# Another order of the five queues for the last four tiles, and one wait of SyncE ahead of the last stores

## The edit

The lists of SP, POOL, ACT, DVE and PE after the loop are put in another order: `scores` of the last three tiles come earlier among PE's projections, `load_r(LAST)` earlier among SP's DMAs, and some feed forward steps later. The warm-up matmuls among them go from 66 to 47. SP also gets a wait until all four parts of the last P have landed, ahead of the stores of the last six tiles. No operation of the computation is added or taken away. The lists of SP, POOL and PE are shown whole; those of ACT and DVE are cut.

```diff
--- before.py
+++ after.py
@@ -304,33 +304,34 @@
         load_r(i + 3)
         if i >= 4:
             store(i - 4)
+    send_v(LAST - 3)
+    load_r(LAST)
     send_o(LAST - 4)
-    send_v(LAST - 3)
+    fetch_v(LAST - 3)
+    spread_K(LAST - 2)
     load_c(LAST)
     fetch_o(LAST - 4)
-    fetch_v(LAST - 3)
-    spread_K(LAST - 2)
+    spread_P(LAST - 3)
     send_v(LAST - 2)
-    load_r(LAST)
-    spread_P(LAST - 3)
     fetch_v(LAST - 2)
-    store(LAST - 7)
+    spread_K(LAST - 1)
     send_o(LAST - 3)
     send_v(LAST - 1)
-    spread_K(LAST - 1)
+    store(LAST - 7)
+    fetch_o(LAST - 3)
+    fetch_v(LAST - 1)
     spread_P(LAST - 2)
-    fetch_o(LAST - 3)
+    spread_K(LAST)
     send_o(LAST - 2)
+    spread_P(LAST - 1)
     fetch_o(LAST - 2)
-    spread_K(LAST)
-    fetch_v(LAST - 1)
-    spread_P(LAST - 1)
     send_v(LAST)
+    store(LAST - 6)
+    send_o(LAST - 1)
     fetch_v(LAST)
-    send_o(LAST - 1)
-    store(LAST - 6)
     fetch_o(LAST - 1)
     spread_P(LAST)
+    sp.wait_ge(pbd_in, 64 * NT)
     store(LAST - 5)
     store(LAST - 4)
     store(LAST - 3)
@@ -477,36 +478,36 @@
         low_x(i + 3)
         low_ctx(i + 3)
         residual2(i - 2)
+    residual(LAST - 4)
+    residual(LAST - 3)
     normalise_P(LAST - 3)
+    bias_Q(LAST - 2)
+    residual(LAST - 2)
+    block_scales(LAST - 5)
     bias_K(LAST - 1)
+    low_o(LAST - 4)
     low_ctx(LAST)
-    bias_Q(LAST - 2)
-    low_o(LAST - 4)
-    residual(LAST - 4)
-    block_scales(LAST - 5)
     normalise_P(LAST - 2)
+    low_x(LAST)
     bias_Q(LAST - 1)
     residual2(LAST - 5)
-    residual(LAST - 3)
-    residual(LAST - 2)
     bias_K(LAST)
-    low_x(LAST)
     low_o(LAST - 3)
     block_scales(LAST - 4)
     normalise_P(LAST - 1)
-    low_o(LAST - 2)
-    residual2(LAST - 4)
     bias_Q(LAST)
     residual(LAST - 1)
+    low_o(LAST - 2)
     block_scales(LAST - 3)
     normalise_P(LAST)
     low_o(LAST - 1)
-    residual(LAST)
+    residual2(LAST - 4)
     block_scales(LAST - 2)
     residual2(LAST - 3)
+    residual(LAST)
     residual2(LAST - 2)
+    block_scales(LAST - 1)
     residual2(LAST - 1)
-    block_scales(LAST - 1)
     residual2(LAST)
 
 
@@ -766,60 +767,60 @@
...
     newton2(LAST - 4)
-    clamp_low(LAST - 5)
-    high_x(LAST)
-    dequantised_T(LAST - 6)
-    keep_o(LAST - 2)
-    clamp_high(LAST - 5)
     high_o(LAST - 3)
     normalise2(LAST - 4)
-    newton1(LAST)
     exponential(LAST - 1)
+    keep_o(LAST - 2)
+    steps_of_y(LAST - 4)
+    mask(LAST)
+    clamp_low(LAST - 4)
+    dequantised_T(LAST - 6)
     normalise1(LAST)
+    clamp_high(LAST - 4)
+    newton2(LAST - 3)
+    keep_o(LAST - 1)
     high_o(LAST - 2)
-    steps_of_y(LAST - 4)
-    clamp_low(LAST - 4)
-    mask(LAST)
-    clamp_high(LAST - 4)
+    normalise2(LAST - 3)
     dequantised_T(LAST - 5)
-    keep_o(LAST - 1)
-    newton2(LAST - 3)
-    normalise2(LAST - 3)
     exponential(LAST)
-    dequantised_T(LAST - 4)
-    newton2(LAST - 2)
     high_o(LAST - 1)
-    normalise2(LAST - 2)
     spread_last_P()
...
@@ -1202,106 +1203,106 @@
         attended(i - 1)
+    ln2_stats(LAST - 5)
     scores_max(LAST - 3)
     less_max(LAST - 3)
+    ln1_var(LAST - 2)
+    ln1_stats(LAST - 1)
+    ln2_mean(LAST - 5)
     V_out(LAST - 2)
-    ln2_stats(LAST - 5)
-    ln2_mean(LAST - 5)
+    dequantise(LAST - 6)
+    ln2_var(LAST - 5)
     exp_sum(LAST - 3)
-    ln1_var(LAST - 2)
-    ln2_var(LAST - 5)
-    ln1_stats(LAST - 1)
+    over_sum(LAST - 3)
     ln1_mean(LAST - 1)
-    over_sum(LAST - 3)
+    ln1_stats(LAST)
+    ln1_var(LAST - 1)
+    Q_T(LAST - 2)
+    P_T(LAST - 3)
+    block_max(LAST - 5)
+    output(LAST - 7)
+    ln1_mean(LAST)
...
-    scaled(LAST - 4)
+    add_steps(LAST - 4)
+    subtract_steps(LAST - 4)
     attended(LAST - 3)
-    add_steps(LAST - 4)
     ln2_stats(LAST - 3)
-    subtract_steps(LAST - 4)
+    ln2_mean(LAST - 3)
+    ln2_var(LAST - 3)
     Q_T(LAST)
-    ln2_mean(LAST - 3)
-    attended(LAST - 2)
-    ln2_var(LAST - 3)
+    output(LAST - 6)
     dequantise(LAST - 4)
-    ln2_stats(LAST - 2)
     scores_max(LAST)
+    block_max(LAST - 3)
     less_max(LAST)
-    output(LAST - 5)
-    ln2_mean(LAST - 2)
-    block_max(LAST - 3)
-    ln2_var(LAST - 2)
     exp_sum(LAST)
     over_sum(LAST)
     over_scale(LAST - 3)
+    output(LAST - 5)
+    P_T(LAST)
     scaled(LAST - 3)
-    P_T(LAST)
-    block_max(LAST - 2)
-    output(LAST - 4)
+    attended(LAST - 2)
+    ln2_stats(LAST - 2)
     add_steps(LAST - 3)
+    ln2_mean(LAST - 2)
+    ln2_var(LAST - 2)
     subtract_steps(LAST - 3)
     attended(LAST - 1)
-    over_scale(LAST - 2)
+    ln2_stats(LAST - 1)
     last_heads_T()
-    scaled(LAST - 2)
-    ln2_stats(LAST - 1)
-    last_low_o()
+    block_max(LAST - 2)
     ln2_mean(LAST - 1)
     ln2_var(LAST - 1)
+    dequantise(LAST - 3)
+    last_low_o()
+    output(LAST - 4)
+    over_scale(LAST - 2)
+    scaled(LAST - 2)
+    block_max(LAST - 1)
     add_steps(LAST - 2)
...
@@ -1499,43 +1500,39 @@
     project_Q(LAST - 2)
     project_K(LAST - 1)
     feed_forward(LAST - 7)
-    project_V(LAST - 1)
     project_Q(LAST - 1)
     scores(LAST - 2)
+    project_V(LAST - 1)
     attend(LAST - 3)
     project_o(LAST - 4)
     project_K(LAST)
+    scores(LAST - 1)
     transpose_xdq(LAST - 6)
     project_V(LAST)
     attend(LAST - 2)
+    project_o(LAST - 3)
+    project_Q(LAST)
     feed_forward(LAST - 6)
-    scores(LAST - 1)
-    project_Q(LAST)
-    project_o(LAST - 3)
+    attend(LAST - 1)
     transpose_xdq(LAST - 5)
-    pe.wait_ge(Q_raw, NT)
-    warm(5, b_Q)
-    project_o(LAST - 2)
-    attend(LAST - 1)
     scores(LAST)
     feed_forward(LAST - 5)
-    warm(3, b_Q)
+    project_o(LAST - 2)
+    pe.wait_ge(Q_raw, NT)
+    warm(6, b_Q)
+    project_o(LAST - 1)
     transpose_xdq(LAST - 4)
+    attend(LAST)
+    warm(4, b_Q)
+    transpose_last_o()
+    feed_forward(LAST - 4)
+    project_o(LAST)
     warm(2, b_Q)
-    feed_forward(LAST - 4)
-    warm(12, b_Q)
-    project_o(LAST - 1)
-    attend(LAST)
-    warm(3, b_Q)
-    transpose_last_o()
+    transpose_xdq(LAST - 3)
+    feed_forward(LAST - 3)
+    warm(9, b_Q)
+    transpose_xdq(LAST - 2)
     warm(5, b_Q)
-    project_o(LAST)
-    transpose_xdq(LAST - 3)
-    warm(2, b_Q)
-    feed_forward(LAST - 3)
-    warm(11, b_Q)
-    transpose_xdq(LAST - 2)
-    warm(2, b_Q)
     feed_forward(LAST - 2)
     warm(12, b_Q)
     transpose_xdq(LAST - 1)
```

More of the change, by code:

```diff
@@ L768, in _ @@
                 clamp_high(i - 2)
-            high_ctx(LAST)
             exponential(LAST - 3)
@@ L774, in _ @@
             mask(LAST - 2)
+            normalise2(LAST - 5)
+            high_ctx(LAST)
             high_o(LAST - 4)
-            normalise2(LAST - 5)
+            high_x(LAST)
             newton1(LAST - 1)
             normalise1(LAST - 1)
+            exponential(LAST - 2)
+            steps_of_y(LAST - 5)
             keep_o(LAST - 3)
-            exponential(LAST - 2)
+            newton1(LAST)
+            clamp_low(LAST - 5)
             mask(LAST - 1)
-            steps_of_y(LAST - 5)
+            clamp_high(LAST - 5)
             newton2(LAST - 4)
-            clamp_low(LAST - 5)
-            high_x(LAST)
-            dequantised_T(LAST - 6)
-            keep_o(LAST - 2)
-            clamp_high(LAST - 5)
             high_o(LAST - 3)
             normalise2(LAST - 4)
-            newton1(LAST)
             exponential(LAST - 1)
+            keep_o(LAST - 2)
[3 more added lines that the diff above has]
+            dequantised_T(LAST - 6)
             normalise1(LAST)
+            clamp_high(LAST - 4)
+            newton2(LAST - 3)
+            keep_o(LAST - 1)
             high_o(LAST - 2)
-            steps_of_y(LAST - 4)
-            clamp_low(LAST - 4)
-            mask(LAST)
-            clamp_high(LAST - 4)
+            normalise2(LAST - 3)
             dequantised_T(LAST - 5)
-            keep_o(LAST - 1)
-            newton2(LAST - 3)
-            normalise2(LAST - 3)
             exponential(LAST)
-            dequantised_T(LAST - 4)
-            newton2(LAST - 2)
             high_o(LAST - 1)
-            normalise2(LAST - 2)
             spread_last_P()
             steps_of_y(LAST - 3)
+            newton2(LAST - 2)
             clamp_low(LAST - 3)
+            normalise2(LAST - 2)
+            dequantised_T(LAST - 4)
+            clamp_high(LAST - 3)
             high_last_o()
-            clamp_high(LAST - 3)
-            steps_of_y(LAST - 2)
             newton2(LAST - 1)
             normalise2(LAST - 1)
+            steps_of_y(LAST - 2)
             dequantised_T(LAST - 3)
@@ L820, in _ @@
             normalise2(LAST)
+            steps_of_y(LAST - 1)
             dequantised_T(LAST - 2)
-            steps_of_y(LAST - 1)
             clamp_low(LAST - 1)
@@ L1204, in _ @@
                 attended(i - 1)
+            ln2_stats(LAST - 5)
             scores_max(LAST - 3)
             less_max(LAST - 3)
+            ln1_var(LAST - 2)
+            ln1_stats(LAST - 1)
```

(80 more changed lines are left out.)

## The computation

```python
Q = (q @ Wq.T + bq).reshape(bs, sl, H, HD)          # q = layernorm(x), H = 16, HD = 32
K = (k @ Wk.T + bk).reshape(bs, sl, H, HD)          # k = v = context
V = (v @ Wv.T + bv).reshape(bs, sl, H, HD)
score = jnp.einsum('bshd,bsgd->bshg', Q, K)
weight = jax.nn.softmax(score, axis=-1)
attn = jnp.einsum('bshg,bsgd->bshd', weight, V).reshape(bs, sl, nf)
x = x + jnp.tanh(g_xattn[0]) * (attn @ Wo.T + bo)
xq, xs, _ = quantize_nvfp4(layernorm(x), x_tensor_scale)   # blocks of 16, fp4 values, fp8 scales
out = jnp.einsum('mbk,nbk->mn', xq * xs[..., None], wdq) * output_scale + bias
x = x + jnp.tanh(g_ffn[0]) * out
```

## The kernel as it stood

| | before |
|---|---|
| time, median of 3 runs | 521.43 us (520.8 to 521.97) |
| the profiled execution's own time | 521.49 us |
| its span | 519.7 us |
| PE busy | 493.8 us, 95% |
| DVE busy | 419.2 us, 81% |
| ACT busy | 342.2 us, 66% |
| POOL busy | 387.1 us, 74% |
| granted PE clock, mean | 0.999 |
| spread of P, from issue to landing, median of 126 | 2.0 us |
| store of one tile, from issue to landing, median of 32 | 3.4 us |
| PE busy in 415.00:437.50 (22.5 us) | 22.34 us |
| PE busy in 463.00:474.00 (11 us) | 9.57 us |
| PE busy in 486.00:496.00 (10 us) | 7.60 us |
| DVE busy in 474.00:486.00 (12 us) | 9.56 us |
| DVE busy in 486.00:496.00 (10 us) | 7.32 us |
| DVE busy in 496.00:508.00 (12 us) | 10.10 us |

### Profiler output for the unedited kernel

How to read it: one execution, slowest core, us unless ns; L and a number is a source line. 1 busy time by engine, 2 the same in 40 slices (tenths; PEclk the granted TensorE clock), 3 DMA queues, 4 the chain that set the end, 5 groups by cost and what they waited for, 6 DMA issues and landing times.

```text
span 519.7 us, 11507 instructions
## 1 busy us (share of the span) xinstructions
PE 493.8 (95%) x3931; PEld 363.5 (70%) x3961; DVE 419.2 (81%) x755; ACT 342.2 (66%) x859; POOL 387.1 (74%) x431
## 2 busy tenths in 40 slices
PE   7899999999999999999999999999999999989776
PEld 2677777777777777777777777777777777766442
DVE  1789998888988888888987888888888888678685
ACT  3567877667776666667776666667776665665573
POOL 7877888877777778877777778877777778586730
PEclk9999999999999999999999999999999999999999
DMA  7777466676667766676776656676676666845301
GB/s 268 253 219 210 146 164 176 164 185 161 184 189 197 193 178 174 164 185 171 184 191 188 188 174 176 162 203 171 169 193 188 185 174 164 195 127 123 124 20 62
DMA packets 124858, 90.18 MB, mean 174 GB/s; under 512 B 74624, under 2 KB 90496, under 8 KB 124800
## 3 DMA queue, kind: packets, MB, share of 16 engines
q1 hardware_dynamic: 124272, 89.31, 62.1%
q10 hardware_dynamic: 528, 0.13, 0.2%
HBM read 47.73 MB, written 24.90 MB: 140 GB/s over the span
## 4 chain that ended last, share of the span: by engine, by line
PE 73%; DVE 7%; DMA 6%; ACT 4%; issue 3%; POOL 3%; SPq 3%; ACTq 0%; DVEq 0%; POOLq 0%
PE bank L1323 20%; PE bank L1325 18%; PE bank L1324 18%; PE bank L1399 6%; PE bank L1386 5%; PE bank L1432 4%; DMA PBD<-PT 2%; DMA wraw<-in_L_xattn_Wq 2%; SPq L219 1%; PE bank L1317 1%; DMA v_scratch<-vN 1%; POOL oTl L411 1%; DMA o_scratch<-oS 1%; DVE WTl_q L844 1%; DVE QA L891 1%
## 5 line engine op out<-in xcount | busy, mean ns | idle before, releaser
L377 POOL TENSOR_TENSOR probs<-probs,srec 128x512 f32<-128x512 f32 x32 | 33.6, 1049 | 78.4 <-DVE srec L910 78.4
L932 DVE SCALAR_TENSOR_TENSOR R<-bank,tg,R 128x512 f32<-128x512 f32 x32 | 24.0, 749 | 42.6 <-PE bank L1325 42.5
L586 ACT ACTIVATE oS<-bank 128x512 f32<-128x512 f32 x31 | 18.5, 597 | 55.7 <-PE bank L1399 55.7
L1323 PE MATMUL bank<-WTh_q,xTh 128*128 128x512 f32 x128 | 53.8, 420 | 0.2 <-DVE WTl_q L844 0.2
L1323 PE MATMUL bank<-WTh_v,cTh 128*128 128x512 f32 x128 | 53.1, 415 | 0.1
L629 ACT ACTIVATE bank<-bank 128x512 f32<-128x512 f32 x32 | 18.6, 582 | 52.1 <-DVE bank L989 52.1
L1323 PE MATMUL bank<-WTh_o,oTh 128*128 128x512 f32 x128 | 50.5, 395 | 2.4 <-POOL oTl L411 1.9
L1323 PE MATMUL bank<-WTh_k,cTh 128*128 128x512 f32 x128 | 51.0, 398 | 1.2 <-DVE KA L885 1.2
L1324 PE MATMUL bank<-WTl_k,cTh 128*128 128x512 f32 x128 | 50.6, 395 | 0.0
L1324 PE MATMUL bank<-WTl_q,xTh 128*128 128x512 f32 x128 | 50.6, 395 | 0.0
L1325 PE MATMUL bank<-WTh_q,xTl 128*128 128x512 f32 x128 | 50.6, 395 | 0.0
(11 more groups left out here) (140 smaller groups left out, 1386.8 us busy)
## 6 DMA issues: line engine op xcount, KB each, us to landing
cin<-in_ctx SPq DMA_DIRECT2D x32, 256.0 KB, 3.0
xin<-in_x_T SPq DMA_DIRECT2D x32, 256.0 KB, 3.0
R<-in_x SPq DMA_DIRECT2D x32, 256.0 KB, 3.3
KBD<-KA SPq DMA_DIRECT2D x128, 64.0 KB, 2.3
v_scratch<-vN SPq DMA_DIRECT2D x32, 256.0 KB, 2.5
VV<-v_scratch SPq DMA_DIRECT2D x32, 256.0 KB, 4.4
out<-R SPq DMA_DIRECT2D x32, 256.0 KB, 3.4
PBD<-PT SPq DMA_DIRECT2D x126, 64.0 KB, 2.0
```

What stands on the lines that cost most here:

```text
L377: pool.tensor_tensor(groups(pr[:, :]), groups(pr[:, :]), srec[:, :].unsqueeze(2).to_broadcast([P, H, PAIR]), ALU.mult).then_inc(pn_ok, 1)
L1323: pe.matmul(bank[:, :], h_, WTh[i][:, k, :], start=(k == 0), stop=False)
```

## Expected

PE bounds the kernel up to the loop's end; from 463 us the last tile's way does. With attend(LAST) about 4.7 us earlier (3 and 1.7) and 1.2 given back, 3.5 us less: 521.4 to 517.9 us, range 514.0 to 521.6.

## Measured

The kernel now needs 1.3% less time.

The kernel after took 514.76 us (median of 4 runs, 514.36 to 515.32), against 521.7 us for the kernel before on the same chip. The ratio is 0.9869, with a 95% interval of 0.9855 to 0.9884: faster by 1.3%, or 6.9 us. The profiled execution took 515.05 us with a span of 513.2 us, which is 6.5 us less than before. Busy times hardly moved, so the gain is idle time that went.

What follows compares the result with a forecast made beforehand.

Steps and rivals of the forecast that it cites:

- PE is full up to the loop's end: Up to the loop's end PE bounds the kernel, and the change leaves that alone.
- the last tile's way: From 463 us: scores(LAST), softmax, spread of P, attend(LAST), output projection, quantisation and feed forward set the end.
- scores(LAST) 3 us earlier: PE's list after the loop: scores(LAST), at 479.07 before, was estimated to start 3 us earlier.
- The cost named against it: SP fetches V of LAST - 1 before spreading P of LAST - 2, so attend(LAST - 2) may come 1 us later.
- that second move: PE's list: project_o(LAST - 2) moves from ahead of scores(LAST) to behind it, priced at about 2.8 us.
- 1.7 us from the wait of SP: Landing of the last P, 4.24 us against a median of 2.0: holding SP's stores back was to gain 1.7 us.
- 1.2 us given back behind it: Tail behind attend(LAST), about 27 us: DVE's added steps behind the last heads' transpose were to cost 1.2 us.

## Looking back

### Why the prediction was right, and where it was not

Main cause. The time fell by 6.9 us because the attention of the last tiles runs earlier: DVE starts to turn the last tile's heads (`last_heads_T`) at 487.36 instead of 493.35, and the tail from there to the start of the last `output` is almost of fixed length (22.6 us in the new order, 23.1 in the old, in every variant). Attention runs earlier by places in the in-order lists, not by less work. With `scores(LAST - 1)` alone put back behind `attend(LAST - 2)` the kernel took 519.38 us, so 4.6 us were lost. With the last context's conversion put back ahead of an exponential that was ready, 518.56 us: 3.8 us. These sum to 8.4 us, more than the whole gain, so they overlap: either one alone makes `scores(LAST)` start near 478.5 instead of 474.77. In the first, 1.35 us of matmul time at a lower granted clock is part of the loss. Whether the two moves would bring the gain in the old order without the rest of the new one was not tried.

**What bounds the kernel.** The prediction said that PE is full up to the loop's end and that from 463 us on the last tile's way sets the end. That held: the differences of the two kernels begin behind the loop, and the tail moves with `attend(LAST)`. What it passed over is the stretch between the two, where one of the causes lies, a wait on ACT at 440.6 to 444.0 that is told below.

**scores(LAST) 3 us earlier.** The prediction gave two reasons: `scores(LAST - 1)` no longer stands behind `attend(LAST - 2)`, and `project_o(LAST - 2)` no longer stands ahead of `scores(LAST)`. Right in direction and undersized: 479.07 became 474.77, 4.3 us. The cost named against it, `attend(LAST - 2)` about 1 us later for the fetch of V ahead of the spread of its P, was there (463.76 became 464.60), though SP began that spread when it had before (459.73 and 459.82); its four issues took 3.45 us instead of 2.43. Both reasons were shown to matter. Putting `scores(LAST - 1)` back made `scores(LAST)` 3.9 us later; putting `project_o(LAST - 2)` back ahead of `scores(LAST)` made it 6.65 us later and the kernel 524.03 us. The prediction priced that second move at the projection's own length, 2.8 us. In that run PE also waited 2.87 us for POOL in front of it, and the granted clock fell to 0.50: the two projections ahead of `attend(LAST)` took 1.5 and 2.7 us longer, 4.2 of the 9.3 us lost. A third reason was missed altogether: ACT's wait of 3.41 us, from 440.6 to 444.0, for the last context, ahead of the exponential of LAST - 3 (ACT's timeline before):

```profile
443.99 0.63 ACT L534 ACTIVATE cTh<-cin 128x512 fp32r<-128x512 f32 x1 [3.41 <-DMA cin<-in_ctx]
444.52 0.61 ACT L580 ACTIVATE probs<-probs 128x512 f32<-128x512 f32 x1
```

PE was busy 10.65 of 11 us from 441 to 452, so a reading of PE alone passes over it. Taken out of the old order, together with DVE's wait of 0.96 us for the last R, it gave 2.3 us (518.98 us).

**1.7 us from the wait of SP.** This is the step that failed. The prediction put the 4.24 us landing of the last P down to the stores that start inside it, and counted 1.7 us for a wait that holds them back. With the wait alone added to the old order, no store was issued beside P and it still took 3.8 us; the kernel took 521.33 us against 521.26, no change. With the new order and no wait, a store started right behind SP's last issue (482.71), the last P landed in 2.2 us, and the kernel took 515.08 us. That two things overlap in a timeline did not make one the cause of the other. The way from `scores(LAST)` to `attend(LAST)` did get shorter by 1.8 us, nearly the number forecast, but that is luck: 1.6 of the 1.8 us lie ahead of the spread of P, from `scores(LAST)` to SP's issue of it. That took 8.20 to 8.22 us in the three kernels of the old order and 6.60 to 6.65 us in the five of the new one. Before, POOL worked on the block scales of LAST - 3 for 1.1 us while `normalise_P(LAST)` could have run; after, it is done with them first. This was read from the traces and no run isolates it. P also lands faster in the new order, with or without the wait, for a reason other than the stores, but only 0.2 us come of that: `attend(LAST)` now stands behind `project_o(LAST - 1)`, with P landed 1.9 us before it.

**1.2 us given back behind it.** The prediction charged this for steps that DVE's list now has behind the turn of the last heads (`output(LAST - 4)`, a block maximum, a reciprocal). The outcome had the other sign: from that turn to the last `output` it went from 23.09 to 22.62 us. The list of DVE did give something back, but 0.30 us and not 1.2: from the turn to the reciprocal of the last tile's scales it took 14.42 us before and 14.72 us after. Behind that, one other move gained 0.75 us. Before, `output(LAST - 2)` stood between `scaled(LAST)` and `dequantise(LAST - 1)` (DVE's timeline before, those two steps):

```profile
508.62 0.69 DVE L980 TENSOR_TENSOR bank<-bank,blk 128x512 f32<-128x512 f32 x1
...
509.97 0.69 DVE L996 SCALAR_TENSOR_TENSOR xdq<-bank,blk 128x512 bf16<-128x512 f32 x1
```

After, it stands ahead of both (the reciprocal, `output(LAST - 2)`, `scaled(LAST)`, `dequantise(LAST - 1)`):

```profile
502.08 0.34 DVE L977 RECIPROCAL blk<-blk 128x32 f32<-128x32 f32 x1
502.34 0.65 DVE L969 SCALAR_TENSOR_TENSOR R<-bank,oscale,R 128x512 f32<-128x512 f32 x1
502.91 0.69 DVE L981 TENSOR_TENSOR bank<-bank,blk 128x512 f32<-128x512 f32 x1
503.51 0.68 DVE L997 SCALAR_TENSOR_TENSOR xdq<-bank,blk 128x512 bf16<-128x512 f32 x1
```

From the reciprocal to `scaled(LAST)` it takes 0.83 us, as before (0.85 us, with a subtraction in between). From there to `dequantise(LAST - 1)` it took 1.35 us and now takes 0.60 us, and from `dequantise(LAST - 1)` to the last `output` 6.47 us in both. This account of the tail was read from the traces, and no run isolates the move.

**The sum.** 3.5 us less was forecast and 6.9 came: 517.9 us against 514.76 us, inside the range of 514.0 to 521.6. What made the forecast too small is, in the measured terms, 1.3 us on `scores(LAST)` and 1.7 us on the tail (0.47 gained where 1.2 were charged); the 1.7 us put on the wait were about right in number by luck and wrong in cause. The spans of the profiled executions differ by 6.5 us and the medians by 6.9.

### What to carry to other kernels

In an interleaved end of a pipeline, follow one late tile back through every engine's list, and look for an instruction that waits for its own input while a ready one of an earlier link stands behind it; the engine that bounds the stage may show hardly a gap at that time (0.35 us in 11 here) and pay later. Price a moved step by the wait that stands in front of it and by what that gap does to the clock, and not by its length alone: one projection of 2.9 us, put back where its input was not there yet, cost 9.3 us here, 4.2 of them in matmuls at the lower clock. Before a slow DMA is put down to its neighbour in the timeline, look for a run in which the neighbour is absent.

### What the runs showed of the hardware

**A landing of 2.2 or about 4 us for the same 64 KB.** In one profiled execution of each kernel, ACT's last part of P took 4.24, 3.75 and 3.83 us in the three kernels of the old order, with and without stores beside it, and 2.2 us in all five kernels of the new order, the one with a store beside it among them. The DMA view of the run with the wait alone, 487.3 to 491.1 us (busy tenths, GB/s, then queues with packets, MB and share of 16 engines):

```profile
DMA  0000008949936995992100000010101001000000
...
q8 instruction: 1, 0.02, 2.1%
```

Nearly all bytes had moved by the middle of the stretch, and then hardly anything went. In that stretch lies one packet of an instruction queue, and 2.1% of 16 engines over 3.8 us are, as an estimate, 1.3 us on one engine; in the kernel before it is one too. The page of the profile counts 32 such packets with 0.52 MB in the kernel before, 16 KB each. The Trainium skill ("Runtime: NRT & Kernel Launch", Instruction fetch mechanics) says that an engine's instruction memory is refilled in 16 KiB blocks through a DMA queue of its own, and these packets agree in size. It also says ("DMA: Bandwidth & Descriptors", Why a DMA increments its semaphore by 16 and not by 1) that the DMA engines of one transfer finish independently, so one that is held up would hold the whole landing. That this packet delayed P is argued and not shown: the kernel after and the run with `project_o(LAST - 2)` put back ahead of `scores(LAST)` have one such packet in the same stretch too, and land P in 2.2 us. The cause of the slow landing stays open.

**The granted clock fell behind gaps of 2.8 and 2.9 us.** With `project_o(LAST - 2)` put back ahead of `scores(LAST)`, PE had idled 2.87 us, with only a transpose of 0.38 us before that and another gap of 0.61 us ahead of the transpose, when it started at 476.99 at full clock; at 478.30 its matmuls went from 0.39 to 0.63 us, and the starts of two in a row from 0.23 to 0.43 us (478.73 to 479.16). The granted clock had fallen from 1.00 to 0.50, from the level of 2.4 GHz to that of 1.2 GHz. With `scores(LAST - 1)` put back behind `attend(LAST - 2)` the same followed on a gap of 2.79 us: at a granted clock of 0.50 a feed forward of four matmuls took 1.89 us instead of 1.04. The kernels before and after kept a clock of 1.00 in all stretches up to `attend(LAST)`; there, warm-up matmuls stand in the longer gaps. In the new order none stands behind the loop ahead of `project_o(LAST - 2)`, where the gaps of both of these runs lie, and the late input cost clock too. The Trainium skill ("TensorE: Matmul & The Clock Gate", Wait — 56ns, not 53.3ns?) gives 426.7 ns from start to start for 512 columns at the lower level, and the 0.43 us agree; the 0.23 us at the higher level are a little above its 215.7 ns.
